# Layer 1 attention: output weights used unsplit in plain fp32 on two partition halves, query products on two halves, output and expert weights in freed arrays

**Profiler page.** One profiled execution on the slowest core, in us unless ns is written; L12 is line 12 of the kernel. 1 busy time (PEld: TensorE's weight loads), 2 busy tenths in 40 slices (PEclk: granted clock), 3 DMA queues, 4 the chain that ended last, 5 costly groups with the idle time before them and its releaser, 6 DMA issues.

```text
span 402.2 us, 6441 instructions; the slowest of 8 cores (397.7 to 402.2 us)
## 1 busy us (share of the span) xinstructions
PE 333.7 (83%) x2178; PEld 288.8 (72%) x2178; DVE 278.4 (69%) x715; ACT 254.9 (63%) x483; POOL 155.2 (39%) x190
## 2 busy tenths in 40 slices
PE   0937886998999999974999994799999999742696
PEld 0825775897989999964999992687778877541475
DVE  2776897578576655426589769879888898624762
ACT  3653668777687779655688635677767767333263
POOL 1275676364374230020000001546657575413134
PEclk9985999999999999998899996999999999886589
DMA  7550211100040010030356440342244330306200
GB/s 199 149 187 17 90 40 50 69 2 1 2 157 2 2 42 10 2 104 2 109 193 222 154 167 27 104 158 81 79 158 156 130 94 25 125 5 238 68 0 7
DMA packets 9007, 34.48 MB, mean 86 GB/s; under 512 B 1488, under 2 KB 2064, under 8 KB 7568
## 3 DMA queue, kind: packets, MB, share of 16 engines
q1 hardware_dynamic: 8256, 33.32, 25.3%
q10 hardware_dynamic: 720, 0.76, 0.7%
HBM read 33.95 MB, written 0.07 MB: 85 GB/s over the span
## 4 chain that ended last, share of the span: by engine, by line
PE 58%; DVE 16%; issue 12%; POOL 6%; ACT 5%; DMA 2%; ACTq 0%; DVEq 0%; POOLq 0%
PE PS L179 11%; PE PS L180 11%; PE PS L181 11%; PE PS L563 8%; PE PS L669 4%; PE PS L681 4%; PE PS L547 3%; DVE KN L1297 2%; DVE KN L1569 2%; POOL rr L1827 2%; DMA vec<-in_vectors 2%; PE PS L737 1%; PE PS L697 1%; DVE MX L1389 1%; PE PS L498 1%
## 5 line engine op out<-in xcount | busy, mean ns | idle before, releaser
L563 PE MATMUL PS<-PT,V 128*128 128x256 f32 x192 | 40.9, 362 | 0.4 <-ACT PT L886 0.4
L1389 DVE TENSOR_REDUCE MX<-PS 128x1 f32<-128x640 f32 (+1 forms) x32 | 28.3, 885 | 12.0 <-PE PS L538 11.7
L927 ACT ACTIVATE prob<-PS,NM,RQ 128x640 f32<-128x640 f32 (+1 forms) x32 | 30.1, 940 | 8.7 <-DVE NM L1392 8.5
L563 PEld LDWEIGHTS PS<-PT,V 128*128 128x128 f32 x192 | 32.7, 190 | 3.9 <-ACT PT L886 0.6
L1827 POOL TENSOR_TENSOR rr<-vv,vec 128x2 f32<-128x2 f32 (+1 forms) x44 | 33.6, 763 | 3.4
L1569 DVE TENSOR_SCALAR KN<-KN,mv,rr 128x128 f32<-128x128 f32 (+1 forms) x64 | 32.2, 552 | 2.9 <-POOL rr L1827 2.8
L179 PE MATMUL PS<-W_hi,ctx_hi 128*128 128x256 f32 x96 | 30.1, 313 | 2.3 <-ACT TV L881 1.6
L892 ACT ACTIVATE prob<-prob,RC 128x640 f32<-128x640 f32 (+1 forms) x32 | 28.3, 884 | 4.1 <-DVE RC L1315 4.0
L179 PE MATMUL PS<-W_hi,QT_hi 128*128 128x256 f32 (+2 forms) x96 | 29.2, 304 | 0.3 <-DVE QT_lo L1776 0.3
L1810 POOL TENSOR_SCALAR ln_v<-mv 128x2 f32<-128x2 f32 (+1 forms) x4 | 0.8, 190 | 73.3 <-DVE mv L1209 65.9
L181 PE MATMUL PS<-W_hi,QT_lo 128*128 128x256 f32 (+2 forms) x96 | 28.6, 298 | 0.0
(11 more groups left out here) (263 smaller groups left out, 1103.5 us busy)
## 6 DMA issues: line engine op xcount, KB each, us to landing
W_raw<-in_w_experts SPq DMA_DIRECT2D x8, 1024.0 KB, 4.9
W_raw<-in_w_groups SPq DMA_DIRECT2D x13, 512.0 KB, 5.3
W_raw<-in_w_groups SPq DMA_DIRECT2D x8, 768.0 KB, 4.4
W_raw<-in_w_groups SPq DMA_DIRECT2D x3, 1024.0 KB, 4.9
W_raw<-in_w_experts SPq DMA_DIRECT2D x5, 608.0 KB, 5.2
W_raw<-in_w_groups SPq DMA_DIRECT2D x10, 256.0 KB, 5.5
XS<-in_w_experts SPq DMA_DIRECT2D x2, 608.0 KB, 4.4
V<-in_w_experts SPq DMA_DIRECT2D x1, 608.0 KB, 4.0
```

The lines of the kernel that those rows point to most:

```text
L563: last = nc.tensor.matmul(bank(6, T - q0, at=q0), V[:, g % 2, k, :], PT[:, p % 2, k, q0:T], start=k == 0, stop=k == seen - 1)
L927: nc.scalar.activation(probs[t][:, 0:w], PS[:, base:base + w], ACT.Exp, bias=NM[:, u % 4, 0:1], scale=RQ[:, col:col + 1], accum_out=SM[:, ...
L1389: nc.vector.tensor_reduce(MX[:, u % 4, 0:1], PS[:, base:base + w], AX.X, ALU.max)\
```

**Old kernel.**

| | us |
|---|---|
| median of 3 runs | 405.29 (404.01 to 406.92) |
| the profiled execution | 404.18 |
| its span on the slowest core (others 397.7 to 400.9) | 402.2 |
| PE busy in the span | 333.7 (83%) |
| DVE busy | 278.4 (69%) |
| ACT busy | 254.9 (63%) |
| POOL busy | 155.2 (39%) |

**Computes.**

```python
q   = _ln(_fp8_linear_pertensor(ln_out, wq, wq_scale, q_in_scale).reshape(b, s, g, hpg, d), qln_w, qln_b)
k   = _ln(...);  v = ...                       # 8 groups g, 2 heads each, head dimension 128
core = _gqa(q, k, v).reshape(b, s, nh * d)     # over the 256 tokens
qx  = _ln(_fp8_linear_pertensor(ln_out, wqx, ...)...)
kx, vx = jnp.split(jnp.einsum('bsi,oi->bso', cond, w_kv_x), 2, axis=-1)
xout = _gqa(qx, kx, vx).reshape(b, s, nh * d)  # over the 512 context tokens
cat  = jnp.concatenate([core, xout], axis=-1)
catq = _div_clamp_fp8(cat, proj_smooth)
return jnp.einsum('bsi,oi->bso', catq, wproj) * (proj_in_scale * proj_w_scale)
```

**Change tried.** The output weights of layer 1 are no longer split: the copy and the subtraction go, and the output product is four plain fp32 matmuls for each group in place of eight fp32r ones, with even m on partitions 0 to 63 and odd m on 64 to 127 of the PSUM bank; the halves are added at the end, on VectorE. The two query products (self and context) are also written to two partition halves, so that the query batch is 128 x 256 instead of 64 x 512, and its copy, statistics, normalisation and transposes follow that shape. All output weights (8 x 512 KB) are loaded into `out_w`, and one expert into `first_expert1`, where arrays of layer 0 attention lay; five experts follow into parts of `out_w` as groups are done, two into W_raw. Group weights have three slots instead of two. ScalarE's first expert copy waits for the last projections and all expert loads instead of the last output product.

```diff
-F_SLOTS = 6
-F_AFTER = (("proj", 4 * GROUPS1 - 4), ("proj", 4 * GROUPS1), ("proj", 4 * GROUPS1), ("outt", GROUPS1),
-           ("wo_lo", GROUPS1 - 1), ("wo_lo", GROUPS1))
+F_AFTER = (None, ("y", 2), ("y", 3), ("y", 4), ("y", 5), ("y", 6), ("proj", 4 * GROUPS1 - 8), ("proj", 4 * GROUPS1 - 4))
+F_ORDER = (1, 2, 3, 4, 6, 5, 7)
...
-        CQ = sb("CQ", [P, 2, 4 * OWN], F32R)
+        CQ = sb("CQ", [P, 2, 4 * OWN])
...
+        out_w, first_expert1 = sb("out_w", [P, GROUPS1 * 4 * H]), sb("first_expert1", [P, FW])
...
-        expert1_slots = (W_raw[:, GW:GW + FW], XS[:, 0:FW], W_raw[:, 0:FW],
-                         V1[:, :, :, :].rearrange("p g k d -> p (g k d)")[:, KEYS + H:KEYS + H + FW],
-                         W_raw[:, GW + FW:GW + 2 * FW], W_raw[:, FW:2 * FW])
+        expert1_slots = (first_expert1[:, :], *(out_w[:, e * FW:(e + 1) * FW] for e in range(5)),
+                         W_raw[:, 0:FW], W_raw[:, O0:O0 + FW])
...
-            flat = (KN[:, 1, 0:256], KN[:, 1, 256:512], KN[0:OWN, 1, 512:1024], SQ[:, 0:256])[k]
+            flat = (KN[:, 1, 0:256], KN[:, 1, 256:512], KN[:, 1, 512:768], SQ[:, 0:256])[k]
...
-            return (i + 1) % 2 * GW
-
-        def out_split(i):
-
-            return 1024 + i % 3 * 4 * H
+            return (i + 1) % 3 * O0
...
             def load_context(i):
                 a = group_raw(i)
-                if i >= 2:
-                    sp.wait_ge(L1["c_lo"], i - 1)
-                sp.dma_start(W_raw[:, a:a + KV0], wg_d[GROUPS0 + i, :, 0:KV0]).then_inc(c_in[i % 2], 16)
+                if i >= 3:
+                    sp.wait_ge(L1["c_lo"], i - 2)
+                sp.dma_start(W_raw[:, a:a + KV0], wg_d[GROUPS0 + i, :, 0:KV0]).then_inc(c_in[i % 3], 16)
 
             def load_projections(i):
                 a = group_raw(i)
-                if i >= 2:
-                    sp.wait_ge(L1["proj"], 4 * (i - 2) + 4)
-                sp.dma_start(W_raw[:, a + KV0:a + O0], wg_d[GROUPS0 + i, :, KV0:O0]).then_inc(g_in[i % 2], 16)
+                if i >= 3:
+                    sp.wait_ge(L1["proj"], 4 * (i - 3) + 4)
+                sp.dma_start(W_raw[:, a + KV0:a + O0], wg_d[GROUPS0 + i, :, KV0:O0]).then_inc(g_in[i % 3], 16)
 
             def load_output(i):
-                a = group_raw(i)
-                if i >= 2:
-                    sp.wait_ge(L1["wo_lo"], i - 1)
-                sp.dma_start(W_raw[:, a + O0:a + GW], wg_d[GROUPS0 + i, :, O0:GW]).then_inc(go_in[i % 2], 16)
+                sp.dma_start(out_w[:, i * 4 * H:(i + 1) * 4 * H], wg_d[GROUPS0 + i, :, O0:GW]).then_inc(out_in, 16)
+
+            def load_expert1(e):
+                if F_AFTER[e]:
+                    used, count = F_AFTER[e]
+                    sp.wait_ge(L1[used], count)
+                sp.dma_start(expert1(e, 0, FW), wf_d[e]).then_inc(f_in, 16)
 
             def wait_split0(e):
                 sp.wait_ge(M0["up_lo"], e + 1)
@@ -424,34 +422,26 @@
 
             wait_split0(E0 - 3)
             load_context(0)
+            load_projections(0)
             wait_split0(E0 - 2)
-            load_projections(0)
-            load_output(0)
-            wait_split0(E0 - 1)
             load_context(1)
             load_projections(1)
-            load_output(1)
+            wait_split0(E0 - 1)
+            load_context(2)
+            load_projections(2)
+            sp.wait_ge(L0["y"], GROUPS0)
+            for i in range(GROUPS1):
+                load_output(i)
+            load_expert1(0)
 
             sp.wait_ge(M0["x_done"], E0)
             for t in range(TT):
                 sp.dma_start(XO[t * OT_ROWS:(t + 1) * OT_ROWS, :], X[0:OT_ROWS, t, :]).then_inc(own_copied, 16)
-            for i in range(2, GROUPS1 + 1):
-                if i < GROUPS1:
-                    load_context(i)
-                    load_projections(i)
-                if i >= 3:
-                    load_output(i - 1)
-            for e in range(G1):
-
-                if e < F_SLOTS:
-                    used, count = F_AFTER[e]
-                    sp.wait_ge(L1[used], count)
-                else:
-                    sp.wait_ge(M1["up_lo"], e - F_SLOTS + 1)
-                    sp.wait_ge(M1["dn_lo"], e - F_SLOTS + 1)
-                if e >= 4:
-                    sp.wait_ge(f_in[e % 4], 16)
-                sp.dma_start(expert1(e, 0, FW), wf_d[e]).then_inc(f_in[e % 4], 16)
+            for i in range(3, GROUPS1):
+                load_context(i)
+                load_projections(i)
+            for e in F_ORDER:
+                load_expert1(e)
...
-                pe.wait_ge(g_in[i % 2], 16 * (i // 2 + 1))
+                pe.wait_ge(g_in[i % 3], 16 * (i // 3 + 1))
                 if k == 2:
                     if i == 0:
                         pe.wait_ge(L1["x_scaled"], 1)
-                    for j in range(2):
-                        for c in range(HC):
+                    for c in range(HC):
+                        for j in range(2):
                             a = XS_Q + (2 * j + c) * OWN
                             w = w0 + Q0 + (2 * c + j) * 256
-                            last = nc.tensor.matmul(PS[0:OWN, at:at + 256], XS[:, a:a + OWN], W_raw[:, w:w + 256],
-                                                    start=c == 0, stop=c == HC - 1)
-                        at += 256
+                            last = nc.tensor.matmul(PS[j * OWN:(j + 1) * OWN, at:at + 256], XS[:, a:a + OWN],
+                                                    W_raw[:, w:w + 256], start=c == 0, stop=c == HC - 1)
...
                 kn = KN[:, 0, n % 2 * 512:(n % 2 + 1) * 512]
-                if k == 2:
-                    for m in range(4):
-                        last = nc.tensor.transpose(turned1[0][:, m * OWN:(m + 1) * OWN], kn[0:OWN, m * P:(m + 1) * P],
-                                                   ident[0:OWN, 0:OWN])
-                else:
-                    for m in range(2):
-                        last = nc.tensor.transpose(turned1[n % 2][:, m * P:(m + 1) * P], kn[:, m * P:(m + 1) * P], ident[:, :])
+                for m in range(2):
+                    last = nc.tensor.transpose(turned1[n % 2][:, m * P:(m + 1) * P], kn[:, m * P:(m + 1) * P], ident[:, :])
                 last.then_inc(L1["turned"], 1)
...
             def output1(i):
 
-                pe.wait_ge(L1["wo_lo"], i + 1)
+                pe.wait_ge(out_in, 16 * GROUPS1)
                 pe.wait_ge(L1["o_q"], i + 1)
                 for m in range(4):
-                    w = out_split(i) + m * H
-                    for part, weights in enumerate((W.hi, W.lo)):
-                        last = nc.tensor.matmul(bank(7, H, rows=OWN), CQ[:, i % 2, m * OWN:(m + 1) * OWN],
-                                                weights[:, w:w + H], start=(i, m, part) == (0, 0, 0),
-                                                stop=(i, m, part) == (GROUPS1 - 1, 3, 1))
+                    half = m % 2 * OWN
+                    last = nc.tensor.matmul(PS[half:half + OWN, 7 * BANK:7 * BANK + H], CQ[:, i % 2, m * OWN:(m + 1) * OWN],
+                                            out_w[:, (4 * i + m) * H:(4 * i + m + 1) * H], start=i == 0 and m < 2,
+                                            stop=i == GROUPS1 - 1 and m >= 2)
                 last.then_inc(L1["y"], 1)
...
-            def wo_hi1(i):
-
-                if i == 0:
-                    act.wait_ge(M0["y"], E0)
-                elif i >= 3:
-                    act.wait_ge(L1["y"], i - 2)
-                act.wait_ge(go_in[i % 2], 16 * (i // 2 + 1))
-                nc.scalar.activation(W.hi[:, out_split(i):out_split(i) + 4 * H],
-                                     W_raw[:, group_raw(i) + O0:group_raw(i) + GW], ACT.Copy).then_inc(L1["wo_hi"], 1)
...
-                    nc.scalar.activation(raw1_batch(k), bank(2, rows=OWN).rearrange("p (n d) -> p n d", d=P), ACT.Copy)\
+                    nc.scalar.activation(raw1_batch(k), bank(2, 256).rearrange("p (n d) -> p n d", d=P), ACT.Copy)\
...
-                    for m in range(2):
-                        last = nc.scalar.activation(Q1[:, i % 2, m * P:(m + 1) * P], src[:, m * P:(m + 1) * P], ACT.Identity,
-                                                    bias=q_ln[:, 2 * m + 1:2 * m + 2], scale=q_ln[:, 2 * m:2 * m + 1])
+                    by_head = src.rearrange("p (h j n) -> p h j n", h=2, j=2)
+                    for j in range(2):
+                        q = Q1[:, i % 2, j * P:(j + 1) * P].rearrange("p (h n) -> p h n", h=2)
+                        last = nc.scalar.activation(q, by_head[:, :, j, :], ACT.Identity,
+                                                    bias=q_ln[:, 2 * j + 1:2 * j + 2], scale=q_ln[:, 2 * j:2 * j + 1])
...
-                if new and i >= 0:
-                    wo_hi1(i + 1)
...
-                    act.wait_ge(L1["y"], GROUPS1)
+                    act.wait_ge(L1["proj"], 4 * GROUPS1 - 2)
                 elif e >= 4:
                     act.wait_ge(M1["up"], e - 3)
```

(58 more changed lines are left out.)

**Predicted.** The prediction took TensorE to bound layer 1 attention; about 6.3 us from seven slots, 2.2 and perhaps 1.5 from the drain, 0.7 given back, made 9.3 us less, rounded to 10: 395.5 us, between 389.5 and 402.

**Outcome.** The kernel now needs 3.1% less time.

The changed kernel takes 392.95 us (median of 4 runs, 392.62 to 393.62), the kernel before 405.5 us (median of 4): ratio 0.969, 95% interval 0.966 to 0.973. The span of the slowest core went from 402.2 to 391.3 us; each of the eight cores is shorter by 7.4 to 13.3 us.

What follows compares the result with a forecast made beforehand.

Steps and rivals of the forecast that it cites:

- the overlap of the halves: Layer 1 attention on PE: only neighbouring products overlap, each set of four takes 1.17 us, net 0.46 us less a slot.
- the hold-up: GpSimd's weight remainder delays a DVE normalisation; removing it saves PE idling of 0.45 us a slot, 1.01 in the last group.
- the drain: After the seven slots, 19.5 us: loses about 2.2 us of hold-up, perhaps 1.5 by clock, gives 0.7 back.
- TensorE bounds the slot, and work on other engines counts only where it makes TensorE wait: Layer 1 attention: PE busy 12.40 of 12.85 us a slot; work taken from others counts only where PE waits.
- slot of 11.95 us: Layer 1 attention: a slot falls by 0.9 us from 12.85 to about 11.95; seven slots give about 6.3 us.
- a better clock: In the drain, where the mean clock was 0.82: a better clock saves perhaps 1.5 us.
- 0.7 us back for the final product and the second addition: In the drain: the second addition into the output rows and the last product cost 0.7 us.
- The 0.7 us rounded up for the first slot's idle time: First slot of layer 1 attention: its idle time rounds the sum of 9.3 us less to 10.
- The loads would hide: Weight loads come earlier and should hide, adding no time; no size given.
- the expert phase would stay: Experts of layer 1, after the drain: their time stays unchanged.
- The strongest way to lose: Halves run one after the other: each slot gains 0.94 us PE work against 0.45 saved idle; 407 us, no own chance given.

**Why the prediction was right, and which steps missed.**

The prediction was 395.5 us between 389.5 and 402; measured were 392.95 us, 12.5 us less than the 405.5 us of before. The direction and the bound were right. Three terms of the sum were mis-sized: the overlap of the halves and the hold-up were put too low, the drain too high.

**The main cause** is on TensorE, which bounds every slot of layer 1 attention: before, it was busy 12.40 us of a 12.85 us slot and waited 0.45 us for one normalisation, which a GpSimd subtraction of the split held up. The change cuts both the work and the wait. The query product runs on two partition halves side by side and takes 1.01 us instead of 1.87 us. The output product in plain fp32 would take 1.87 us on one half; side by side it takes 1.08 us, little more than the 0.93 us of the split form, and so the split, with its hold-up, could go. The slot is 11.48 us. With both products put on one half and the split still gone, the kernel took 404.3 us, 0.997 of the time before (0.995 to 1.000), in slots of 13.21 us full of TensorE work. With the queries alone on one half it took 399.0 to 399.5 us, with the output product alone on one half 398.5 us, and with the two operations of the split alone put back as mere work 401.05 us.

**TensorE bounds the slot, and work on other engines counts only where it makes TensorE wait: right.** With queries on one half the slot grew by 0.91 us for 0.86 us more in their product, and the 0.9 us more on VectorE was hidden. When ScalarE's copy and GpSimd's subtraction were put back as mere work, TensorE's work stayed at 11.47 us a slot and the slot grew to 12.37 us by one wait of 0.90 us for the VectorE normalisation; the kernel took 401.05 us. In the slots those operations cost through that one wait.

**The size of the overlap: mis-sized.** The prediction let only neighbouring products overlap, five record times of 0.234 us for a set of four, 1.17 us, and took 0.46 us off TensorE's work in a slot. The sets take 1.01 and 1.08 us, and in the two products TensorE gave up 0.86 - 0.15 = 0.71 us (its whole busy time in a slot fell by 0.97 us, from 12.40 to 11.43; the rest is in small pieces such as the query transposes). With the order within a set changed to half 0, half 0, half 1, half 1 the output product took 1.09 us and the kernel the same time (0.970 of before), so the overlap does not hang on neighbours. Eight records in 1.01 to 1.09 us against 1.87 to 1.91 us on either half alone is 1.7 to 1.9 times as fast. The Trainium skill, TensorEngine Tiling (Array Packing), section Key Properties, says that different tiles of the array can load weights and multiply in parallel; by that rule the halves overlap, and the trace agrees, with 1.01 us for what took 1.87 us.

**The hold-up was worth 0.45 us a slot: too little.** The slot fell by 1.37 us. The queries account for 0.91 us by their own put-back, the output product takes 0.15 us back, and what is left, about 0.6 us, is the hold-up and small pieces. In the faster kernel the same GpSimd subtraction of 2.39 us costs 0.90 us, as TensorE gets to the wait earlier: 1.89 us after the subtraction starts, where it got there 2.32 us after it before. The losses do not add up to the gain: both products put back on one half cost 11.3 us (404.3 against 392.95) and the split work put back costs 8.1 us, together 19.4 us, though the whole change gave 12.5. Most of the excess is the output product: on one half in plain fp32 it takes 1.87 us, which the kernel before, with 0.93 us, never paid. But the queries alone on one half (6.4 us) and the split work (8.1 us) also make 14.5 us, more than 12.5, and the longer wait (0.90 against 0.45 us a slot) adds to that. Neither loss can be read as a share of the gain. The prediction's slot of 11.95 us was 0.47 us too long for these two reasons, about 3.3 us over seven slots.

**The drain: the clock went the other way.** The prediction took 2.2 us off the drain for the hold-up and 1.5 us by a better clock, and put 0.7 us back for the final product and the second addition, 3.0 us in all. Measured from the last group's token-key projections (about 4 us ahead of the 19.5 us that the prediction took) to the last product, it went from 24.62 to 23.60 us, 1.0 us. Its first part, up to the start of the second-last output product, fell from 14.6 to 11.8 us: the last group's scores took 2.80 us at half clock before and 1.56 us at full clock after, and the other 1.6 us came ahead of them, where the hold-up had been (2.2 forecast). But its second part, to the end of the last product, grew from 9.9 to 11.7 us. There TensorE's granted clock, full until then, was 0.62, 0.50 and 0.50 in the three windows up to the end, where the kernel before had fallen to half twice and come back, with 0.98 and 1.00 in its last two windows. The windows of both, after first, then before:

```profile
337.30:342.30 5.00, 1.59 (x5) 0.69 (x5) 2.33 (x7) 2.06 (x7) 1.39 (x2) 1.00 0.23 92
342.30:345.20 2.90, 2.83 (x14) 1.70 (x14) 0.00 (x0) 0.49 (x3) 0.00 (x0) 0.62 0.00 0
345.20:348.90 3.70, 2.85 (x12) 2.63 (x12) 0.00 (x0) 2.67 (x4) 0.00 (x0) 0.50 0.01 2
348.90:354.10 5.20, 2.05 (x9) 0.85 (x8) 1.24 (x4) 0.00 (x0) 1.39 (x2) 0.50 0.00 0
```

```profile
344.90:348.60 3.70, 2.66 (x18) 2.33 (x18) 2.53 (x2) 1.47 (x4) 2.19 (x1) 0.88 0.54 219
348.60:351.90 3.30, 2.82 (x6) 1.18 (x4) 1.16 (x3) 0.00 (x0) 0.00 (x0) 0.61 0.00 0
351.90:357.90 6.00, 3.22 (x14) 2.85 (x14) 1.18 (x5) 2.37 (x7) 1.39 (x2) 0.72 0.00 0
357.90:360.40 2.50, 1.60 (x12) 1.42 (x12) 0.00 (x0) 0.81 (x1) 0.00 (x0) 0.98 0.00 0
360.40:364.60 4.20, 1.12 (x8) 0.90 (x8) 1.24 (x4) 0.01 (x1) 1.39 (x2) 1.00 0.69 237
```

The columns are the window, its length, the busy times of PE, PEld, DVE, ACT and POOL, the granted clock (1.00 is 2.4 GHz, 0.50 is 1.2 GHz), and the DMA's share and GB/s. Just before the fall in the kernel after, PE was busy 1.59 of 5.00 us. The last output product took 1.99 us on seven of the eight cores and 1.10 us on the eighth, which had the full clock; before it took 1.11 to 1.16 us on all eight. With the two operations of the split put back as mere work, and nothing else changed, it took 1.10 to 1.14 us on all eight cores again, and the half clock lay on the second-last product (1.98 us on the slowest core): the first part of that drain took 14.76 us and the second 9.96 us, much as before. With the queries alone on one half the last product was as short (1.10 to 1.13 us) on seven cores. So each of these two put-backs takes the half clock off the last product. With the output product on one half, alone or with the queries, most cores fell to half clock during the last product, which then took up to 3.6 us. In the kernel after, the place of the half clock cost 1.8 us of the 2.8 us won ahead of it. What in TensorE's work times the fall stays open.

**The 0.7 us rounded up for the first slot's idle time** did not show apart: the first two slots gave 2.7 us together, as much for each as the later slots. **The loads would hide, the expert phase would stay: right,** within 0.4 us over the 37 us behind the last output product. **The strongest way to lose, halves one after the other, was priced at 407 us;** made so, the kernel took 404.3 us.

In sum, seven slots gave 9.6 us instead of 6.3, and the drain 1.0 us instead of 3.0. The errors went opposite ways and partly cancelled, so the forecast of 395.5 us lies closer to the result than its terms do. The slots, the drain and 0.4 us behind them make the 10.9 us between the two profiled executions (404.18 and 393.28 us); the other 1.6 us between the medians are in no trace.

**What to carry to other kernels.**

Where products have 64 output rows, put independent ones, or parts of one sum, on the two partition halves: here plain fp32 (1.08 us for four) then came close to a prepared split in fp32r (0.93 us), so that the preparation could be dropped. The price of a wait depends on how early the waiting engine comes to it: the same hold-up cost 0.45 us in the slower kernel and 0.90 us in the faster one, so read it from the slower kernel as too low, and do not add up the losses of separate put-backs. In a drain, look at which products will fall into the half-clock stretch before you count on a shorter one.

**What the runs showed of the hardware that I had not expected.**

- Four fp32 products of 128 x 64 by 128 x 256, two for each half, take 1.01 to 1.09 us whether the halves alternate or come in blocks; on one half, either one, they take 1.87 to 1.91 us. The trace does not show which record goes to which half, so why the order makes no difference is open.
- The GpSimd subtraction of 2.4 us stretches a VectorE normalisation (two instructions) of 0.60 us to 2.67 us when it starts within 0.1 us behind it, in every slot. The first of the two instructions then takes 2.41 us. The Trainium skill, in SBUF — State Buffer, section SBUF: two separate sides, says that GpSimd and such VectorE instructions as use the second pair of ports share that pair under an exclusive lock held for the whole instruction; the trace agrees, as that first instruction ends 0.09 us after the subtraction and the second, of 0.33 us, follows it.
- On the core with the full clock (granted 1.00, 2.4 GHz) the last output product took 1.10 us, at half clock (0.50, 1.2 GHz) 1.99 us. On one half alone it took 1.87 to 1.91 us at full clock and up to 3.6 us on cores with a mean granted clock of 0.53, so the overlap of the halves holds at both levels.
- A change moved TensorE's half clock from one product of the drain to another: the last output product took 1.99 us on seven of eight cores in the changed kernel, 1.10 to 1.14 us on all eight with the split's copy and subtraction put back with unused results, and 1.10 to 1.13 us on seven of eight with the queries put back on one half.
